# Attention normalisation: the mean from row means of kv, the eviction centred, the squares streamed, and the folds moved

**Trace summary.** The page is one execution under the profiler, slowest core; times in us unless marked ns, Lnnn a source line. Parts: engine busy times, 40 slices in busy tenths (PEclk is TensorE's granted clock), DMA queues, the critical chain, the costliest instruction groups (busy, mean ns, idle before and its releaser), DMA issues.

```text
span 1685.4 us, 20559 instructions; the slowest of 8 cores (1675.3 to 1685.4 us)
## 1 busy us (share of the span) xinstructions
PE 1587.1 (94%) x7424; PEld 717.4 (43%) x7424; DVE 584.6 (35%) x927; ACT 577.3 (34%) x898; POOL 12.5 (1%) x27
## 2 busy tenths in 40 slices
PE   2899999999888988988799999999999999999999
PEld 0344444444333433433344444444444444444444
DVE  0665665245556466666992010000000100001001
ACT  2544541446655664664301303204023031140220
POOL 0000000000000000000000000000000000000000
PEclk9999999999999999999899999999999999999999
DMA  9963222412313332544873011120110111200101
GB/s 192 209 161 115 76 94 91 92 49 106 145 50 129 122 107 95 150 150 101 215 152 108 26 38 63 38 87 1 57 69 31 38 57 45 82 0 32 69 13 38
DMA packets 22704, 147.14 MB, mean 87 GB/s; under 512 B 2768, under 2 KB 2768, under 8 KB 11472
## 3 DMA queue, kind: packets, MB, share of 16 engines
q1 hardware_dynamic: 19296, 118.57, 19.8%
q0 software_dynamic: 3312, 27.26, 9.3%
HBM read 122.76 MB, written 50.33 MB: 103 GB/s over the span
## 4 chain that ended last, share of the span: by engine, by line
PE 86%; DVE 7%; issue 3%; DMA 2%; ACT 1%; DVEq 0%; SPq 0%; ACTq 0%
PE psum L255 23%; PE psum L375 23%; PE psum L275 13%; PE psum L191 12%; PE psum L338 6%; PE psum L361 3%; DMA ident<-cst_b 2%; DVE w L672 1%; DVE d L623 1%; DVE d L650 1%; PE psum L212 1%; DVE w L715 1%; PE psum L242 1%; PE psum L244 1%; PE psum L222 1%
## 5 line engine op out<-in xcount | busy, mean ns | idle before, releaser
L255 PE MATMUL psum<-l3c,w 128*128 128x512 bf16 x2048 | 447.1, 381 | 8.9 <-ACT h_sb L484 8.9
L484 ACT ACTIVATE h_sb<-psum,cf 128x512 bf16<-128x512 f32 x256 | 175.0, 687 | 644.0 <-PE psum L255 644.0
L375 PE MATMUL psum<-h_sb,w 128*128 128x512 bf16 x1792 | 387.9, 379 | 0.0
L255 PEld LDWEIGHTS psum<-l3c,w 128*128 128x128 bf16 x2048 | 201.0, 98 | 252.8 <-issue 13.0
L729 DVE SCALAR_TENSOR_TENSOR outc<-psum,cf,x_sb 128x512 f32<-128x512 f32 x64 | 47.6, 750 | 741.3 <-PE psum L375 726.6
L375 PEld LDWEIGHTS psum<-h_sb,w 128*128 128x128 bf16 x1792 | 175.3, 98 | 211.4
L338 PE MATMUL psum<-prod,wo_sb 128*128 128x512 bf16 x512 | 137.4, 410 | 38.3 <-DVE prod L654 20.6
L275 PE MATMUL psum<-wk_sb,ln 128*128 128x512 bf16 x512 | 120.2, 386 | 19.3 <-DVE ln L571 19.3
L275 PE MATMUL psum<-wv_sb,ln 128*128 128x512 bf16 x512 | 116.4, 380 | 0.0
L191 PE MATMUL psum<-ln,wq_sb 128*128 128x512 bf16 x512 | 114.9, 379 | 0.1
L191 PE MATMUL psum<-ln,wu_sb 128*128 128x512 bf16 x512 | 111.8, 379 | 1.0 <-ACT h_sb L484 1.0
(11 more groups left out here) (67 smaller groups left out, 1062.2 us busy)
## 6 DMA issues: line engine op xcount, KB each, us to landing
x_sb<-xt SPq DMA_DIRECT2D x11, 2048.0 KB, 10.6
x_d<-x_sb SPq DMA_DIRECT2D x8, 2048.0 KB, 14.7
x_sb<-x_d SPq DMA_DIRECT2D x8, 2048.0 KB, 8.4
outT<-outc SPq DMA_DIRECT2D x64, 256.0 KB, 2.2
xa<-xt SPq DMA_DIRECT2D x4, 2048.0 KB, 16.3
ln_d<-ln SPq DMA_DIRECT2D x8, 1024.0 KB, 13.2
ln<-ln_d SPq DMA_DIRECT2D x8, 1024.0 KB, 4.8
w<-w1t POOLq DMA_DIRECT2D x8, 1024.0 KB, 8.1
```

What stands on the lines that cost most here:

```text
L255: mm = e.matmul(b, w[:, k * 512 + (jc % 4) * 128:k * 512 + (jc % 4 + 1) * 128], ch(l3c[t % 2], k), start=(k == 0), stop=(k == 7), skip_gro ...
L375: mm = e.matmul(bank(c % 4), w2_sb[jc // 4][:, (jc % 4) * 1024 + c * 128: (jc % 4) * 1024 + (c + 1) * 128], h_sb[:, jc * T:(jc + 1) * T], ...
L484: e.activation(h_sb[:, jc * T:(jc + 1) * T], bank(bank_of[("h", t, jc)]), AF.Gelu, bias=b1s[:, jc:jc + 1]).then_inc(a_h, 1)
```

**Old kernel.**

- median of 3 executions: 1686.01 us (1682.64 to 1688.69)
- the profiled execution: 1687.03 us, span of its slowest core 1685.4 us
- spans of the 8 cores: 1675.3 to 1685.4 us
- mean granted TensorE clock: 0.987 to 0.989 of full speed
- TensorE matmul busy: 1587.1 us (94%), 7424 matmuls
- VectorE / ScalarE busy: 584.6 us (35%) / 577.3 us (34%)
- matmuls of the feed-forward block, L255, L375 and L361: 447.1 + 387.9 + 55.4 us
- matmuls of q, u and o (L191, L191, L338): 114.9 + 111.8 + 137.4 us

**Task.**

```python
x = L0_attn_query                                   # (8, 4096, 1024)
h = _layernorm(x)
q = relu(_heads(h @ Wq + bq)); k = relu(_heads(h @ Wk + bk))     # 16 heads of 64
v = _heads(h @ Wv + bv);       u = h @ Wu + bu
kv = einsum('bhnd,bhne->bhde', k, v)                # 64 x 64 per head, over all rows
kv = clip(abs(kv), 0.01, 100.0) * sign(kv)
out = einsum('bhnd,bhde->bhne', q, kv)  -> (b, n, 1024)
mu, var = mean(out, -1), var(out, -1)
out = (out - mu) * rsqrt(var + 1e-5) * ln_w + ln_b
x = x + (u * out) @ Wo + bo
s = _layernorm(x)
lt = s[:, 1:17]; even, odd = lt[:, ::2], lt[:, 1::2]
m1 = outer products of even[:, :4], odd[:, :4] as (4096, 1024)   # one per sequence
m2 = outer products of even[:, 4:], odd[:, 4:] as (1024, 4096)
g = gelu(s @ (W1 + scale * m1).T + b1)              # hidden size 4096
x = x + g @ (W2 + scale * m2).T + b2
```

**Patch.**

- The mean of the attention output is no longer summed from its evicted chunks. VectorE makes `mk`, the mean over the columns of each row of the block-diagonal kv, once; TensorE multiplies q by it (`mean2`, 8 matmuls per tile), and ScalarE copies the result to one of the `ub` buffers.
- The attention product is evicted by VectorE, which subtracts the mean in the same instruction (`center`); before, ScalarE copied it and VectorE subtracted later. The variance is then the mean of the squares, and the subtraction of the squared mean is gone.
- Each chunk is squared by ScalarE and summed by TensorE right behind the centring (`stats2(t, c)`), during the output projection of the tile before; before, all 16 sums of a tile came after the fourth chunk of q.
- The product with the scale and the reciprocal deviation (`normed`) is made for 5 chunks ahead of the work on the second layernorm (`apply3`), into six buffers in place of two; that work is now all ahead of the gates, where half of it was behind them.
- The folds of w1 come one step earlier, and that of block 3 lies between the last step's residuals.

```diff
     order = []
     for j in range(8):
         order.append(("q", 0, j))
-    for j in range(8):
-        order.append(("at", 0, j))
     for t in range(NT):
         for j in range(8):
+            if t == 0:
+                order.append(("at", 0, j))
             order.append(("q", t + 1, j) if t < 7 else ("h", 0, j))
         for c in range(8):
             order.append(("u", t, c))
...
             for i in range(4):
                 order.append(("f", 0, 4 * (t - 2) + i))
         for j in range(8):
-            order.append(("o", t, j))
             if t < 7:
                 order.append(("at", t + 1, j))
+            order.append(("o", t, j))
     for jc in range(8, NHC):
         order.append(("h", 0, jc))
     for c in (4, 5, 6, 7):
...
-    sq2 = at("sq2", 4096, BF16, W2O + 24 * KB)
     x_sb = at("x_sb", 4096, F32, W2O + 32 * KB)
-    xb3 = at("xb3", 4096, BF16, W2O + 48 * KB)
+    xb1 = at("xb1", 4096, BF16, W2O + 48 * KB)
+    xb3 = [at("xb3_%d" % i, T, BF16, W2O + 48 * KB + KB * i) for i in range(4)]
+    sq2 = [at("sq2_%d" % i, T, BF16, W2O + 52 * KB + KB * i) for i in range(2)]
+    zs = at("zs", T, F32, W2O + 54 * KB)
     lnb = at("lnb", 4096, BF16, W2O + 56 * KB)
     q_sb = at("q_sb", 4096, BF16, HO)
-    xb2 = at("xb2", 4096, BF16, HO + 8 * KB)
+    xc2 = at("xc2", 4096, BF16, HO + 8 * KB)
...
-    xb1, ln_a, d1 = xb3, ln1, d2
...
+    pz = [at("pz%d" % i, T, F32, W2O + 28 * KB + 2 * KB * i) for i in range(2)]
+    zb = [d2[0], d2[1], pz[0], pz[1], zs, d2[0], d2[1], zs]
...
             e.matmul(b, kvbd[:, j * 128:(j + 1) * 128], ch(q_sb, j), start=True, stop=True,
                      skip_group_check=True).then_inc(p_at, 1)
-        def stats2(t):
+        def mean2(t):
             if t:
-                e.wait_ge(v_v2, t)
-                e.wait_ge(v_d2, 8 * t)
-            for c in range(8):
-                e.wait_ge(a_s2, 8 * t + c + 1)
-                e.matmul(bank(0), jm[:], ch(xb2, c), start=(c == 0), stop=(c == 7),
-                         skip_group_check=True)
-                mm = e.matmul(bank(1), jm[:], ch(sq2, c), start=(c == 0), stop=(c == 7),
-                              skip_group_check=True)
-            mm.then_inc(p_s2, 1)
+                e.wait_ge(a_m2, t)
+            else:
+                e.wait_ge(v_a1, 64)
+            e.wait_ge(a_q, 8 * t + 8)
+            for k in range(8):
+                mm = e.matmul(bank(0), mk[:, k:k + 1].to_broadcast([128, 128]), ch(q_sb, k),
+                              start=(k == 0), stop=(k == 7), skip_group_check=True)
+            mm.then_inc(p_m2, 1)
+        def stats2(t, c):
+            if c == 0 and t:
+                e.wait_ge(a_r2, 2 * t - 1)
+            e.wait_ge(a_s2, 8 * t + c + 1)
+            e.matmul(bank(1), jm[:], sq2[c % 2][:], start=(c == 0), stop=(c == 7),
+                     skip_group_check=True).then_inc(p_s2, 1)
         def stats3(t, c):
             if c == 0 and t:
                 e.wait_ge(v_v3, t)
                 e.wait_ge(v_d3, 8 * t)
             e.wait_ge(a_s3, 8 * t + c + 1)
-            e.matmul(bank(2), jm[:], ch(xb3, c), start=(c == 0), stop=(c == 7),
+            e.matmul(bank(2), jm[:], xb3[c % 4][:], start=(c == 0), stop=(c == 7),
                      skip_group_check=True)
             e.matmul(bank(3), jm[:], sq3[c % 2][:], start=(c == 0), stop=(c == 7),
                      skip_group_check=True).then_inc(p_s3, 1)
...
                 e.wait_ge(a_kv, 4)
             b = turn("q", 0, j)
             proj(b, wq_sb, ln1[0], j).then_inc(p_q, 1)
-        e.wait_ge(v_kvc, 3)
-        for j in range(8):
-            attn(0, j)
+        e.wait_ge(v_kvc, 5)
+        mean2(0)
         for t in range(NT):
             if t == 0:
                 e.wait_ge(d_l1[1], 16)
...
                 e.wait_ge(d_w["wo"], 16)
             elif t < 7:
                 e.wait_ge(d_l1[(t + 1) % 2], 16 * ((t + 1) // 2 + 1))
+            if t:
+                stats2(t, 7)
             for j in range(8):
+                if t == 0:
+                    attn(0, j)
                 if t < 7:
                     b = turn("q", t + 1, j)
                     proj(b, wq_sb, ln1[(t + 1) % 2], j).then_inc(p_q, 1)
                 else:
                     ffn1(0, j)
-                if t and j < 2:
+                if t == 0:
+                    stats2(0, j)
+                elif j < 2:
                     stats3(t - 1, 6 + j)
-                if j == 3:
-                    stats2(t)
             for c in range(8):
                 b = turn("u", t, c)
                 proj(b, wu_sb, ln1[t % 2], c).then_inc(p_u, 1)
+            if t < 7:
+                mean2(t + 1)
             if 2 <= t <= 5:
                 if t == 2:
                     e.wait_ge(v_lc, 2)
...
                                       ident[:], start=True, stop=True, skip_group_check=True)
                     mm.then_inc(p_f, 1)
             for j in range(8):
+                if t < 7:
+                    attn(t + 1, j)
                 b = turn("o", t, j)
                 for k in range(8):
                     if j == 0:
...
                                   ch(prod, k), start=(k == 0), stop=(k == 7),
                                   skip_group_check=True)
                 mm.then_inc(p_o, 1)
-                if t < 7:
-                    attn(t + 1, j)
+                if t < 7 and j:
+                    stats2(t + 1, j - 1)
                 if j >= 2:
                     stats3(t, j - 2)
...
             e.activation(ch(q_sb, j), bank(bank_of[("q", t, j)]), AF.Relu,
                          bias=bqs[:, j:j + 1]).then_inc(a_q, 1)
-        def evict_at(t, j):
-            e.wait_ge(p_at, 8 * t + j + 1)
+        def square2(t, c):
+            e.wait_ge(v_at, 8 * t + c + 1)
+            if 8 * t + c >= 2:
+                e.wait_ge(p_s2, 8 * t + c - 1)
+            e.activation(sq2[c % 2][:], ch(xc2, c), AF.Square).then_inc(a_s2, 1)
+        def mean2(t):
+            e.wait_ge(p_m2, t + 1)
             if t:
-                e.wait_ge(v_d2, 8 * (t - 1) + j + 1)
-            e.copy(ch(xb2, j), bank(bank_of[("at", t, j)])).then_inc(a_at, 1)
-        def square2(t, c):
-            e.wait_ge(a_at, 8 * t + c + 1)
-            if c == 0 and t:
-                e.wait_ge(p_o, 8 * t)
-            e.activation(ch(sq2, c), ch(xb2, c), AF.Square).then_inc(a_s2, 1)
+                e.wait_ge(v_pr, 8 * t - 2)
+            e.copy(ub[8 * t % 3][:], bank(0)).then_inc(a_m2, 1)
+        def rstd2(t):
+            e.wait_ge(p_s2, 8 * t + 8)
+            if t:
+                e.wait_ge(v_z2, 8 * t)
+            e.activation(rs2[:], bank(1), AF.Ln, bias=eps_c).then_inc(a_r2, 1)
+            e.wait_ge(a_r2, 2 * t + 1)
+            e.activation(rs2[:], rs2[:], AF.Exp, scale=-0.5).then_inc(a_r2, 1)
         def evict_u(t, c):
             e.wait_ge(p_u, 8 * t + c + 1)
             n = 8 * t + c
+            if c == 0:
+                e.wait_ge(v_at, n + 8)
             if n >= 3:
                 e.wait_ge(v_pr, n - 2)
             e.activation(ub[n % 3][:], bank(bank_of[("u", t, c)]), AF.Identity,
...
                 if jc == 0:
                     e.wait_ge(p_at, 64)
                 if jc == 8:
-                    e.wait_ge(v_d2, 64)
-                    e.wait_ge(p_s2, 8)
+                    e.wait_ge(v_z2, 64)
                 if jc == 16:
                     e.wait_ge(v_pr, 64)
                 if jc == 22:
...
         for j in range(8):
             evict_q(0, j)
-        for j in range(8):
-            evict_at(0, j)
         for t in range(NT):
             def next_q(j):
                 evict_q(t + 1, j) if t < 7 else evict_h(0, j)
-            for c in range(5):
-                square2(t, c)
-            if t:
+            if t == 0:
+                mean2(0)
+                for j in range(8):
+                    square2(0, j)
+                    next_q(j)
+                rstd2(0)
+            else:
+                rstd2(t)
+                next_q(0)
+                if t < 7:
+                    next_q(1)
                 if t > 1:
                     e.wait_ge(v_a3, 8 * (t - 1))
                 mean_sq(t - 1, rs3, p_s3, 8 * t, a_m3, 2)
-            for c in range(5, 8):
-                square2(t, c)
-            if t:
+                if t < 7:
+                    next_q(2)
                 rstd(t - 1, rs3, v_v3, a_r3)
-            next_q(0)
-            next_q(1)
-            next_q(2)
-            if t:
-                e.wait_ge(v_z2, 8 * t)
-            mean_sq(t, rs2, p_s2, t + 1, a_m2, 0)
-            next_q(3)
-            rstd(t, rs2, v_v2, a_r2)
-            for j in range(4, 8):
-                next_q(j)
+                for j in range(3 if t < 7 else 1, 8):
+                    next_q(j)
             for c in range(8):
                 evict_u(t, c)
+            if t < 7:
+                mean2(t + 1)
             if 2 <= t <= 5:
                 for i in range(4):
                     f = 4 * (t - 2) + i
...
```

(90 more changed lines are left out.)

**Estimate beforehand.** TensorE was taken to bound the kernel, waiting about 7.5 us per second-stage step. Seven intervals (49 us), the first step (5 us) and the tail (6 us) gave 60 us saved: 1626 us expected, between 1611 and 1646.

**Outcome.** New time over old: 0.9695, so faster.

The changed kernel takes 1633.67 us (median of 9 executions, 1633.07 to 1636.85). Its ratio to the kernel before is 0.9695, with a 95% interval of 0.9683 to 0.9708: 3.05% faster. A few executions in which one die ran at a lower clock are left out of every comparison here, and where a kernel had some, its other times are listed one by one.

The account below looks back on a forecast made before the run.

Parts of the forecast that it names:

- The mechanism of the second stage: Second stage: TensorE waits about 7.5 us a step on VectorE's late scaling, gating and residual; the change leaves 1 us.
- the tail: After the second stage: TensorE stands still around 808 to 814 us, ScalarE awaiting a variance behind two folds; about 6 us saved.
- the first step: First step of the second stage, whose stops are shorter: saves about 5 us.
- seven intervals: Second stage, from one output projection to the next: each saves about 7 us, 49 us together.
- 7.5 us of waiting: A second-stage step of 58.60 us before the change: matmuls need 50.1 us plus about 1 us, the rest is waiting.
- 1 us of waiting in a step: Second stage after the change: TensorE's remaining wait, the mean's 8 matmuls filling the 1.6 us until the last gate.
- The early scaling: VectorE starts scaling some 4 us into the step, so gates alone follow the u groups; no size of its own.
- The fold between the residuals: Tail: one fold of 5.38 us moves from ahead of the last variance; about 6 us saved with the clock.
- everything saved ahead of the tail reaches the end: Whole kernel: second-stage savings of 49 and 5 us and the tail's 6 us add to 60 us, with no weight-load term.

**Why the prediction missed, and what in it held.**

The forecast was 1626 us (1611 to 1646), a gain of 60 us; measured were 1633.67 us, a gain of 52 us. The time lies in the range, and the direction is right. The mechanism of the second stage holds. What failed is the tail: the forecast gave the weight loads no term, and waiting for them gave back 8.4 us on the slowest core.

**The main cause.** In the kernel before, TensorE stood at the output projection of every step, because VectorE had still to subtract, scale and gate when the last u group was done, and half of a layernorm stood ahead of the first residual. The 512 output matmuls lost 38.3 us in waits (1.2 after the change) and, behind them, 16.6 us at the lower of TensorE's two clocks (137.4 against 120.8 us for the same matmuls; the granted clock of a step was 0.97 before and 1.00 after). The change moves eight subtractions of 0.69 us per tile out of the stretch between the last residual and the last gate into the output projection of the step before, where VectorE used to wait for TensorE, and clears the layernorm from ahead of the residual. VectorE's busy time in a step did not fall (33.98 us before, 33.87 after); it lies elsewhere. A step went from 58.7 to 50.1 us, or to 52.2 where it also holds the short matmuls (f) that prepare the folds, and the second stage lost 54.3 us.

That the load in that stretch counts was tested: with one more subtraction of 0.69 us per chunk put back there, the kernel took 1665.8 us, so 32 of the 52 us were gone again. With half of the layernorm put back behind the gates it took 1648 to 1653 us, so that place is worth 14 to 19 us. The same place cleared in the kernel before, with nothing else, made it slower, 1693.4 us against about 1684: the wait only moved, from the residual to the gates and to ScalarE's evictions of q behind a later variance. The sizes fit: four layernorm chunks moved into the stretch cost VectorE 4 x 1.37 = 5.5 us, and the eight subtractions free 8 x 0.69 = 5.5 us. So the order pays only together with the lighter stretch.

What stays open is the rest. With the subtractions' load put back the changed kernel is still 19 us faster than the kernel before, and 28 us faster than the kernel before with the layernorm cleared, though VectorE has nearly the same work in the stretch in both. Some 3 to 5 us of the 19 can be the fold between the residuals. The other candidates, the squares summed as they come instead of behind the fourth chunk of q, and the mean from q and `mk`, were not tried alone; one thing seen is that TensorE stood 25.9 us before the q and u matmuls in the slower of the two kernels and 5.7 in the other.

**The second stage, predicted 54 us, measured 54.3, the split off and the sum in part luck.** The forecast put 5 us on the first step and 7 us on each of seven intervals behind it, 49. Its own terms, 7.5 us of waiting less 1 us that stays, give 6.5 us an interval, or 45.5. From the first q projection to the second output group the first step brought only 0.9 us (54.3 before, 53.4 after), and from there to the last residual the gain was 53.4 us. The two errors, 4.1 and 4.4 us, cancel. The step that the forecast was worked out from holds the short matmuls, and such steps gained 6.3 to 7.7 us, as it said. But before the change a step took 58.4 to 59.9 us with them and 58.7 without, so they cost nothing where TensorE would have waited anyway; after it, steps without them take 50.1 us and gained 8.6 us or more. The prediction allowed 1 us of waiting in a step. In the steps without the short matmuls there is none: the mean's eight matmuls, 1.73 us, cover the last gate to within 0.2 us. In the others TensorE stands 0.9 us for ScalarE's evictions of the short ones.

**The early scaling carried nothing.** The prediction described it, the product with scale and reciprocal deviation made for five chunks ahead of the layernorm, as part of how the gates come in time. With it put back beside the gates the kernel took 1633.7 to 1634.6 us, the same. That kernel kept the added buffers (`zb` has five different ones, not six), so what they are worth was not tried. VectorE then waits less for the u groups and is as early at the end.

**The fold between the residuals, predicted 6 us, measured 4.7 up to the first output matmul of the feed-forward block.** The mechanism was right: the last variance and with it ScalarE's evictions come sooner, and the wait for them fell from 8.9 to 4.3 us. But with the fold put back the kernel took 1636.3 us, only 2.7 more. The rest of its gain is hidden under the next point.

**The step that failed: that everything saved ahead of the tail reaches the end.** The prediction added its 54 and 6 us up to 60 and put the weight loads of the tail at nothing, without a reason. The blocks 5 to 7 of w1 and then all eight of w2 come one after the other, and the first of them may start only when the last u group has released its buffer. That group moved by 49.6 us (774.2 to 724.6) and not by 56.6, since the waiting that the change takes from the last step lay behind it; and the chain of loads got longer, from 105.2 us between its first and last issue to 110.9. In the kernel before the last block was issued at 879.4 us, its output matmuls needed it at 852.8 + 7 x 6.9 = 901 us, and the loads were hidden. Now it lands at 844.6, and they need it at 791.5 + 48.3 = 839.8. The wait is 7.4 us in place of 1.2, and TensorE ran part of what follows at a lower clock (busy 57.7 us in place of 55.4). With one block fetched earlier, in a gap of the load queue before the last u group, the wait fell to 2.0 us on the slowest core and to 1.2 on the others, and the kernel took 1627.9 and 1628.4 us, within 2.4 us of the forecast. This shows that the loads held back most of the difference.

The wait differs from core to core. In the profiled execution of the changed kernel, without the early load, it was between 0.6 and 7.4 us, and the three cores that waited 2.0 to 2.3 us ended at 1623.4 to 1624.6 us, under the forecast. The metric takes the slowest core, so it pays for the latest chain of loads of the eight.

Why single loads took 8.1 us or up to 15.5 is seen only in part: the one of 14.8 us was issued 3 us after a 2 MB store of the residual stream had been issued from another queue. The Trainium skill, "DMA: Bandwidth & Descriptors", section "Issuing engines are not separate DMA queues", says that transfers issued by different engines run on the same 16 DMA engines and interleave. The trace agrees in that the load before it, which had the store beside it for only its last 2.4 us, took 8.5 us. No run took the store away.

**What to carry to other kernels.**

When one engine waits once per step for another that is busy only 60% of the step, look at where in the other's queue the work lies, and move what can be done early into the stretch in which that engine waits; the sum need not shrink. After each such gain, compare every serial chain that is not on the path, weight loads above all, with its new deadline: subtract its start and its needed time, not its busy share. Slack has to be read in each kind of step, since the one without the fold said nothing of those with it.

**What the runs showed that was not expected.**

- A wait costs more than its idle time. For the same 512 matmuls of the output projection the lower clock behind the waits cost about 16.6 us (137.4 us of busy time in place of 120.8) on top of 37.1 us of idle time, nearly half as much again.
- A weight operand that is one column repeated 128 times costs nothing extra: the mean's matmuls with `mk` have weight loads of 97 ns and stand 0.216 us apart (8 in 1.73 us), like those with full weights.
- A deferral on one engine can surface on a third. With the layernorm moved in the kernel before, TensorE waited 25.8 us before the u matmuls in place of 1.0, 19.8 of them for evictions of q by ScalarE, which itself waited up to 6.8 us for a variance from VectorE.
